# One GpSimd product of 128x1024 for a state step's readout, in place of two of 128x512

## The edit

For all steps but the last, GpSimd waits for both scans of the step and multiplies both chunks in one instruction, with the row of C repeated over the chunks; the instruction raises hC_ok by 2. The last step keeps a single product of chunk 0 (VectorE makes chunk 1).

```diff
-                for c in range(NC if n < B * NS - 1 else 1):
-                    pool.wait_ge(S["h_ok"], NC * n + c + 1)
-                    pool.tensor_tensor(hC[n % AHEAD][:, c, :], hs[n % AHEAD][:, c, :],
-                                       Cb[n // PAIR % RING][:, n % PAIR, :], ALU.mult).then_inc(S["hC_ok"], 1)
+                pair = Cb[n // PAIR % RING][:, n % PAIR, :]
+                if n < B * NS - 1:
+                    pool.wait_ge(S["h_ok"], NC * (n + 1))
+                    pool.tensor_tensor(hC[n % AHEAD][:, :, :], hs[n % AHEAD][:, :, :],
+                                       pair.unsqueeze(1).broadcast_to([P, NC, L]), ALU.mult).then_inc(S["hC_ok"], NC)
+                else:
+                    pool.wait_ge(S["h_ok"], NC * n + 1)
+                    pool.tensor_tensor(hC[n % AHEAD][:, 0, :], hs[n % AHEAD][:, 0, :], pair, ALU.mult)\
+                        .then_inc(S["hC_ok"], 1)
```

## What the kernel has to compute

```python
def _selective_scan(u, dt, A, Bm, Cm, D):
    dA = jnp.exp(dt[..., None] * A)
    dBu = (dt * u)[..., None] * Bm[:, :, None, :]
    ...
    _, h = jax.lax.associative_scan(combine, (dA, dBu), axis=1)
    y = jnp.einsum('blds,bls->bld', h, Cm)
    return y + u * D
```

## Where the time went without the edit

| | before |
|---|---|
| median of three runs | 477.95 us (476.64 to 478.44) |
| the profiled execution's own time | 476.57 us |
| its span in the profile | 474.8 us |
| TensorE busy | 302.7 us (64%) |
| VectorE busy | 316.2 us (67%) |
| ScalarE busy | 242.0 us (51%) |
| GpSimd busy | 225.6 us (48%) |
| mean granted TensorE clock | 0.777 |

### One profiled run, no edit

The page is one execution under the profiler, slowest core; times in us unless marked ns, Lnnn a source line. Parts: engine busy times, 40 slices in busy tenths (PEclk is TensorE's granted clock), DMA queues, the critical chain, the costliest instruction groups (busy, mean ns, idle before and its releaser), DMA issues. The chain is left out here.

```text
span 474.8 us, 6098 instructions
## 1 busy us (share of the span) xinstructions
PE 302.7 (64%) x1710; PEld 236.2 (50%) x1710; DVE 316.2 (67%) x629; ACT 242.0 (51%) x516; POOL 225.6 (48%) x200
## 2 busy tenths in 40 slices
PE   3840596854667665439565563894858898638770
PEld 2320554644444444337342442793747897537760
DVE  5149998899969669996886896666656943302000
ACT  2278257894143856415364730892533556515550
POOL 4002565996444468846246796652426520360303
PEclk9985598798797765559795655898767799959995
DMA  7951121212120111211102006541102451065422
GB/s 216 343 174 69 45 90 47 75 60 78 34 88 1 48 44 45 88 45 46 44 26 72 18 22 209 186 159 43 69 0 82 159 174 68 19 200 151 157 90 61
DMA packets 36560, 43.28 MB, mean 91 GB/s; under 512 B 3034, under 2 KB 26051, under 8 KB 36528
## 3 DMA queue, kind: packets, MB, share of 16 engines
q1 hardware_dynamic: 34528, 40.33, 25.6%
q0 software_dynamic: 1200, 2.30, 1.7%
q10 hardware_dynamic: 800, 0.27, 0.2%
HBM read 25.99 MB, written 7.08 MB: 70 GB/s over the span
## 5 line engine op out<-in xcount | busy, mean ns | idle before, releaser
L1375 POOL TENSOR_TENSOR hC_room<-hs_room,Cb 128x512 f32<-128x512 f32 x127 | 159.4, 1278 | 157.6 <-DVE hs_room L1128 147.2
L1128 DVE TENSOR_TENSOR_SCAN hs_room<-dA,psX 128x512 f32<-128x512 f32 x128 | 148.7, 1204 | 0.0
L581 PE MATMUL psB<-parts,pick 96*128 96x512 bf16 x64 | 31.1, 486 | 111.6 <-DVE psX L1120 111.0
L588 PE MATMUL psY<-ident,hC_room 128*128 128x128 f32 x512 | 91.4, 338 | 1.6 <-POOL hC_room L1375 1.5
L588 PEld LDWEIGHTS psY<-ident,hC_room 128*128 128x128 f32 x512 | 81.8, 178 | 11.0 <-issue 5.8
L581 PEld LDWEIGHTS psB<-parts,pick 96*128 96x128 bf16 x64 | 6.7, 104 | 128.5 <-issue 126.8
L932 ACT ACTIVATE hh<-psU,w1s 128x128 f32<-128x128 f32 x108 | 30.8, 367 | 43.3 <-PE psU L708 43.1
L884 ACT ACTIVATE dA<-room,Aneg 128x512 f32<-128x512 f32 x64 | 42.2, 712 | 19.3 <-DVE hs_room L1128 16.6
L708 PE MATMUL psU<-xsT,w1s 128*128 128x128 f32 x216 | 35.7, 318 | 19.2 <-ACT xsT L923 19.1
L1120 DVE TENSOR_TENSOR psX<-dtu,psB 128x512 f32<-128x512 f32 x64 | 41.0, 686 | 9.9 <-PE psB L581 7.7
L884 ACT ACTIVATE dA<-dt,Aneg 128x512 f32<-128x512 f32 x64 | 42.6, 720 | 8.2 <-DVE hs_room L1128 4.3
(11 more groups left out here) (231 smaller groups left out, 457.4 us busy)
## 6 DMA issues: line engine op xcount, KB each, us to landing
Cb<-c_rows SPq DMA_DIRECT2D x32, 512.0 KB, 3.8
w1s<-w_raw SPq DMA_DIRECT2D x37, 259.0 KB, 2.6
w_raw<-in_L_ffn_w_dram SPq DMA_DIRECT2D x16, 256.0 KB, 5.7
x_tiles<-xe SPq DMA_DIRECT2D x7, 256.0 KB, 3.8
room<-x_tiles SPq DMA_DIRECT2D x5, 256.0 KB, 3.2
y_tiles<-room SPq DMA_DIRECT2D x5, 256.0 KB, 3.1
xt<-in_L_attn_x_dram SPq DMA_DIRECT2D x4, 256.0 KB, 2.8
out_dram<-base SPq DMA_DIRECT2D x8, 128.0 KB, 1.9
```

The costliest lines, as they stand in the source:

```text
L581: pe.matmul(psB[:, :], pick[:, s:s + 1].broadcast_to([3 * BC, P]), parts[b % 2][:, :], start=True, stop=True).then_inc(S["Bb_mm"], 1)
L588: t = pe.matmul(psY[:, j, c * P:(c + 1) * P], src[:, c, j * P:(j + 1) * P], ident[:, :], start=first and j % 2 == 0 and c == 0, stop=True, ...
L1128: dve.tensor_tensor_scan(hs[n % AHEAD][:, c, :], dA[n % AHEAD][:, c, :], psX[c][:, :], 0.0, ALU.mult, ALU.add).then_inc(S["h_ok"], 1)
L1375: pool.tensor_tensor(hC[n % AHEAD][:, c, :], hs[n % AHEAD][:, c, :], Cb[n // PAIR % RING][:, n % PAIR, :], ALU.mult).then_inc(S["hC_ok"], 1)
```

## Forecast, written ahead of the run

VectorE was taken to set the pace; GpSimd's saving came out of idle time and the later product fitted TensorE's slack, so only a small addition for its wait was allowed: 478.1 us, between 475.2 and 481.0.

## Measured

Run time went up by 2.3%.

The changed kernel took 488.48 us (median of four runs, 486.52 to 488.52) and the kernel before, with one more run, 477.29 us: a ratio of 1.0226, with a 95% interval of 1.0186 to 1.0267. The forecast was 478.1 us, between 475.2 and 481.0.

What follows compares the result with a forecast made beforehand.

Steps and rivals of the forecast that it cites:

- VectorE sets the pace of the step: Where the change acts, VectorE's two injections and two scans set a state step's pace, some 3.6 us with nothing between.
- GpSimd saves about 0.14 us a step: One wide product replaces two on GpSimd: 2.36 us against 2.50 us, near 9 us over 63 steps, from idle time.
- The product ends some 1.0 us later: In the shown step GpSimd's wide product starts a scan later and ends at 374.33, where the pair ended at 373.31.
- Who needs it?: TensorE adds the product 4.9 us behind the scans' end; it is ready at 2.6 us, leaving 2.3 us of slack.
- Nothing on the path moves: Even at the end, the last single product ends near 383.4, before TensorE starts the last sums at 384.33.
- only once, 1.5 us: TensorE's earlier wait for a product, said to have happened once; it may grow by up to 1 us.
- The way to a slower kernel: GpSimd also has the next block's wide products; TensorE's sum waits about 1.1 us in three stretches: 481.3 us; slower 0.12.

## Looking back

### Why the prediction was wrong

**The main cause.** In each of 63 steps GpSimd multiplies what VectorE's two scans leave. With the change that product ends 2.5 us behind the scans, where it ended 1.5 us behind them, and in 12 of the steps VectorE has other instructions right there, most of them small, that can't run while GpSimd's product runs; in 11 of the 12 the trace shows one that stood still. An instruction of 8 elements a partition that needs 0.17 us took 2.25 us in the changed kernel, from its start 0.12 us into the product to the product's end. VectorE's busy time rose by 7.9 us, all of it in these instructions, and VectorE sets the pace; that is most of the 11.2 us by which the kernel got slower. With the product held back in those 12 steps until VectorE is done, and so later still, the kernel took 468.73 us in place of 488.48 us, which shows it.

**VectorE sets the pace of the step.** Right: scans and injections kept their durations, and the loss came in VectorE's own time.

**GpSimd saves about 0.14 us a step, 9 us of busy time, out of its idle time.** Right in size: its busy time fell by 9.1 us, and none of it reached the end.

**The product ends some 1.0 us later.** Right: its end moved from 1.54 to 2.51 us behind the scans in the step that was compared.

**"Who needs it?" Only TensorE's sum, with 2.3 us of slack, so "Nothing on the path moves".** The slack was there: TensorE's matmuls waited 1.7 us in all for products, and 1.5 us before (its weight loads 2.7 and 2.4 us, which the prediction's "only once, 1.5 us" left out). The conclusion is the step that failed. It asked who waits for the product's data, and not who can't run while the product runs. The profile before had the sign in it: line 1041, on 8 elements a partition, had a mean of 810 ns, beside 172 ns for line 1042 on a tile of the same size. With the early narrow products put back in the 12 steps alone the kernel took 479.14 us, though the other 51 products were still late and the kernel before took 476.60 us beside it: lateness by itself costs little.

**The way to a slower kernel: TensorE's sum waits 1.1 us in three stretches, 481.3 us.** It did not occur. A dependency on GpSimd's order did cost something elsewhere: in step 58 the transfers by which GpSimd scatters rows for the experts stand behind the product, and the third one left 2.69 us behind the scans where it had been 1.71 us. In the profiled execution the load of these rows then followed the last scatter by 3.77 us in place of 2.25 us. Why is open: in the three other kernels whose third scatter left as late or later (with two narrow products behind both scans, with narrow products in the 12 steps alone, with the wide product held back) it followed by the old 2.25 us.

**Width or wait.** With two narrow products that both wait for both scans the kernel took 487.88 us. So of the change's two parts the wait is what costs; one wide instruction in place of two is by itself neither shown to help nor to harm (488.48 against 487.88 us, with overlapping runs). With the products held back in the 12 steps the two parts together still cost 1.7 us (468.73 against 467.01 us); 1.1 us of it is one instruction of VectorE, of 128x1024 elements, that a product of the step before still shut out.

### What to carry to other kernels

Before moving GpSimd work in time, look not only at who needs its result but at what VectorE runs meanwhile: here instructions with two SBUF inputs and `tensor_scalar` stood still until the product had ended. A tiny instruction with a mean far over its least duration (810 ns beside 170 ns) is the sign, as a stand of this kind is counted as busy. A wait that put GpSimd's product behind VectorE's small instructions, where the consumer has slack, made this kernel 1.9% faster.

### What the runs showed of the hardware

- The stand is as long as what is left of GpSimd's instruction, however small VectorE's is: 2.25 us for 128x8 elements behind a product of 2.35 us, and 1.15 and 1.19 us behind two products of 1.25 us each.
- Between two GpSimd products that follow each other without a gap, a waiting VectorE instruction got in, and the next one was shut out by the second product (1.15 and 1.19 us with both narrow products behind both scans; 0.41 and 1.20 us in the kernel before, lines 1040 and 1041).
- GpSimd's product starts 0.16 us behind the end of the scans, and by then VectorE has gone on: in step 17 of the changed kernel line 1041 began 0.08 us ahead of the product and took its 0.17 us, and line 1042 began 0.12 us into it and took 2.25 us. The two starts are 0.2 us apart.
- It goes the other way too: in step 11 of the changed kernel line 1089 began 1.1 us into one wide product, ran once that had ended, until 94.11 us, and the next wide product, queued right behind the first, took 3.34 us, where the median is 2.36 us.
